# Slab's own attention: landmark scores as 64-row matmuls on two row tiles

**Profile.** The page is one execution under the profiler, slowest core; times in us unless marked ns, Lnnn a source line. Parts: engine busy times, 40 slices in busy tenths (PEclk is TensorE's granted clock), DMA queues, the critical chain, the costliest instruction groups (busy, mean ns, idle before and its releaser), DMA issues.

```text
span 712.1 us, 26981 instructions; the slowest of 8 cores (707.5 to 712.1 us)
## 1 busy us (share of the span) xinstructions
PE 650.4 (91%) x10289; PEld 527.8 (74%) x10289; DVE 586.2 (82%) x1480; ACT 540.8 (76%) x1172; POOL 463.1 (65%) x462
## 2 busy tenths in 40 slices
PE   0879989678999999999999999999999999999997
PEld 0546679457778888888888778888888878788686
DVE  4757366488999899998988899998899989999984
ACT  1704533367788999889998899988999888888765
POOL 1330081488886788877888878887788866666331
PEclk9957999899999999999999999999999999999999
DMA  6600010132243332253323522244222422222200
GB/s 179 128 13 2 2 32 5 60 90 72 73 125 90 98 92 62 77 146 98 98 63 83 156 76 77 61 112 129 76 76 63 120 62 61 62 62 62 61 6 15
DMA packets 41551, 53.87 MB, mean 76 GB/s; under 512 B 13012, under 2 KB 19154, under 8 KB 41426
## 3 DMA queue, kind: packets, MB, share of 16 engines
q1 hardware_dynamic: 41426, 52.17, 27.2%
HBM read 19.31 MB, written 0.33 MB: 28 GB/s over the span
## 4 chain that ended last, share of the span: by engine, by line
PE 69%; issue 4%; ACT 3%; DVE 3%; POOL 0%; DVEq 0%; ACTq 0%
PE psum L1577 9%; PE psum L1564 9%; PE psum L1486 8%; PE psum L1446 6%; PE psum L1455 6%; PE psum L1448 6%; PE psum L1447 5%; PE psum L1524 4%; PE psum L1462 3%; PE psum L1547 3%; PE psum L1536 2%; PE psum L1480 2%; PE psum L1617 1%; PE psum L1541 1%; PE psum L1599 1%
## 5 line engine op out<-in xcount | busy, mean ns | idle before, releaser
L1243 DVE TENSOR_TENSOR rc<-psum,tab 128x512 f32<-128x512 f32 x124 | 85.6, 691 | 21.1 <-ACT sq L1096 9.9
L1025 POOL TENSOR_TENSOR rc<-rc,rs 128x512 f32<-128x512 f32 x62 | 79.2, 1278 | 35.4 <-DVE rs L1243 35.4
L991 POOL TENSOR_TENSOR qkn<-rc,r 128x512 f32<-128x512 f32 x62 | 64.7, 1043 | 53.3 <-DVE r L1367 53.3
L1446 PE MATMUL psum<-wqkv_hi,xs_hi 128*128 128x512 f32 x186 | 85.5, 460 | 7.3 <-DVE rs L1243 5.8
L1243 DVE TENSOR_TENSOR rs<-psum,tab 128x512 f32<-128x512 f32 x124 | 84.3, 680 | 0.0
L997 POOL TENSOR_TENSOR rc<-rc,rs 128x512 f32<-128x512 f32 x62 | 79.5, 1283 | 0.3 <-DVE rs L1243 0.3
L1039 POOL TENSOR_TENSOR e<-e,rden 128x512 f32<-128x512 f32 x62 | 64.7, 1043 | 21.5 <-DVE rden L1334 21.5
L1313 DVE TENSOR_REDUCE ss<-sq 128x16 f32<-128x1024 f32 x62 | 75.0, 1209 | 0.0
L1448 PE MATMUL psum<-wqkv_hi,xs_lo 128*128 128x512 f32 x186 | 74.5, 401 | 0.0
L1447 PE MATMUL psum<-wqkv_lo,xs_hi 128*128 128x512 f32 x186 | 74.3, 399 | 0.0
L1133 ACT COPY pT<-psum 64x512 f32<-64x512 f32 x124 | 72.0, 580 | 0.9 <-PE psum L1536 0.2
(11 more groups left out here) (214 smaller groups left out, 1702.5 us busy)
## 6 DMA issues: line engine op xcount, KB each, us to landing
v<-vtok SPq DMA_DIRECT2D x186, 128.0 KB, 2.4
stage<-in_L_ffn_Wqkv SPq DMA_DIRECT2D x36, 256.0 KB, 3.7
v<-vtok SPq DMA_DIRECT2D x124, 64.0 KB, 2.0
wo_sb<-in_L_ffn_Wo SPq DMA_DIRECT2D x6, 512.0 KB, 6.7
w_sb<-in_L_ffn_W SPq DMA_DIRECT2D x6, 341.0 KB, 4.6
xtok<-in_hidden SPq DMA_DIRECT2D x2, 512.0 KB, 6.8
consts<-in_constants SPq DMA_DIRECT2D x1, 849.0 KB, 11.7
w_sb<-in_L_ffn_W SPq DMA_DIRECT2D x6, 128.0 KB
```

Source lines behind the costliest of these rows:

```text
L1025: nc.gpsimd.tensor_tensor(whole, whole, rs[:, u.half, 0, :, :, :].rearrange("p h f d -> p (h f d)"), ALU.add)\
L1243: last = nc.vector.tensor_tensor(out, by_head, tab[:, u.layer % 2, i, u.t:u.t + 1, :].rearrange("p t (f d) -> p t f d", f=2) .broadcast_to ...
L1446: nc.tensor.matmul(out_bank, xs_hi[:, u.slot, :], wqkv_hi[:, lb, c], start=True, stop=False)
```

**Starting point.**

- median of 3 runs: 713.34 us (712.68 to 714.94)
- the profiled execution's own time: 714.01 us
- its span on the profiled core (core 3): 712.1 us
- spans of the cores: 707.5 to 712.1 us
- TensorE busy with matmuls: 650.4 us (91%)
- VectorE busy: 586.2 us (82%)
- ScalarE busy: 540.8 us (76%)
- GpSimd busy: 463.1 us (65%)
- granted TensorE clock in the drain, 658 to 700 us: 1.00 of full speed
- matmul passes and weight loads of the changed line: 20 and 20, the first at 659.9 us

**Computes.**

```python
x = L0_attn_hidden_states                       # (2, 2048, 128)
xn = _layernorm(x)
x = x + _L0_attn_ref(xn, ...) + _L0_ffn_ref(xn, ...)   # Nystrom attention; 6 layers of local attention and FFN
...
# _L0_attn_ref: 16 heads of 8 features, 64 landmarks
sim1 = jnp.einsum('bhid,bhjd->bhij', q, k_l)    # queries against landmark keys: what the change touches
attn1 = jax.nn.softmax(sim1, axis=-1)
out = attn1 @ (attn2_inv @ (attn3 @ v))
```

**Change tried.** The two matmuls of `own_scores` read only the 64 rows in which their eight heads' keys are not zero: the first rows 0 to 63, the second rows 64 to 127, of `qTa` and of `klb`. `rows(c)` is `slice(64 * c, 64 * c + 64)`. Columns, banks, semaphores and the order of the work stay.

```diff
                         for c in range(2):
-                            last = nc.tensor.matmul(bA[c][:, :], qTa[:, t * P:(t + 1) * P],
-                                                    klb[:, c * UH:(c + 1) * UH, :].rearrange("p h m -> p (h m)"), start=True, stop=True)
+                            last = nc.tensor.matmul(bA[c][:, :], qTa[rows(c), t * P:(t + 1) * P],
+                                                    klb[rows(c), c * UH:(c + 1) * UH, :].rearrange("p h m -> p (h m)"), start=True, stop=True)
                         last.then_inc(d_s, 1)
```

**Estimate beforehand.** The prediction took TensorE to bound the kernel in the pipeline's drain: about 0.6 us saved a call, 3.0 us for five, less about 0.5 us lost, leaves about 2.5 us off 713.34: 710.8 us, 8 times in 10 between 709.4 and 713.1.

**After the run.** Change in run time: -0.18%.

| | before | after |
|---|---|---|
| median of 21 runs | 713.1 us | 712.4 us |
| ratio, 95% interval | | 0.9982 (0.9974 to 0.9989) |
| profiled execution: span of its slowest core | 712.1 us (core 3) | 710.8 us (core 0) |
| from the first own_scores to the last transposes of fin_turn | 49.54 us | 48.31 us |
| granted TensorE clock in that stretch | 1.00 | 1.00 |

Executions in which the cores of a die were disturbed count in the two medians, but not in the ratio and not in the single times given further down. The medians differ by 0.7 us. The ratio says 0.18% faster, 1.3 us of 713.1 (by its interval 0.8 to 1.9 us): a real gain, and within 0.3%.

A forecast was written before the change was run, and what follows sets the result against it.

The forecast's parts named there:

- the case that only the inner two passes overlap: In each own_scores call, only the middle two of four passes run side by side: 0.43 us saved, 2.15 us at most.
- Each pass keeps its length, and the gain comes from two row tiles side by side: In own_scores, a 512-column pass stays 0.43 us with fewer rows; only passes overlapping on the two row tiles save time.
- About 0.6 us a call, 3.0 us for five: Saving expected in own_scores, between 0.43 us a call (inner two passes overlap) and 0.86 (all four pair up).
- All five calls lie on the path, and only something like 0.5 us is lost: In the pipeline's drain, TensorE bounds through all five own_scores calls, 9.03 us together; about 2.5 us of gain reaches the end.
- a gain of 0.2 to 0.5 us: Part of the third own_scores call's saving expected to be kept, since own_weighted behind it needs ScalarE's copy ending at 675.38 us.
- The strongest case for slower: In own_scores, 64-row passes do not overlap and weight loads show: 0.1 us more for each of 20 passes, 715.3 us; slower 0.05.

**Why the time fell in the range and the gain was half of the forecast.**

The prediction gave 710.8 us (709.4 to 713.1), with 0.57 for a gain of over 0.3%. The median, 712.4 us, fell inside the range, but the gain was half of the 2.5 us forecast: 1.3 us, 0.18%. It fell within 0.3%, to which only 0.38 was given. The range reached from a gain of 0.2 us to one of 3.9, so that the time fell inside says little for the sum behind it. The prediction's 2.15 us for the case that only the inner two passes overlap is 0.301% of 713.34, just outside the 0.3% in which it was put, unless some of it is lost. The drain below is the stretch from the start of the first own_scores to the start of the last transposes; it took 49.54 us before and 48.31 after.

- **Each pass keeps its length, and the gain comes from two row tiles side by side.** Right. The row tiles are rows 0 to 63 and 64 to 127 of TensorE. A pass takes 0.43 us with 128 or 64 rows, and with both matmuls put on the same 64 rows a call took 1.91 us in place of 1.72, against 1.06 us on two tiles. The Trainium skill, "TensorE: Matmul & The Clock Gate", says in the table under "Why this matters for your kernels" that small matmuls whose slices lie in distinct row groups run concurrently, started at most 4 ns apart, and that a single matmul of 32 rows takes the time of one of 128. The trace agrees in kind, for 64 rows, with pairs 6 to 7 ns apart.
- **About 0.6 us a call, 3.0 us for five.** Right for the call, in part by luck, and too high for TensorE. A call went from 1.72 to 1.06 us (the second from 1.79). The guess lay between an overlap of the inner two passes, 0.43 us, and of all four, 0.86; in fact all four paired up, and 0.10 us in the first pass and 0.09 behind the last took part of it back. The passes beside the call lost 0.15 us more, 0.09 in front and 0.06 behind: counted with them, an undisturbed call gave 0.51 us. The prediction had no such cost in its sum.
- **All five calls lie on the path, and only something like 0.5 us is lost.** Wrong, and this is the step that failed. Of over 3 us, 1.2 arrived. The main cause: only two of the five calls, the second and the fourth, set the end. With those two alone put on two row tiles, the drain was 48.30 us, as with all five (48.31); with the other three alone, 49.54, as before; and with those three cut to 64 columns, 0.33 to 0.43 us each, and the others left at 128 rows, still 49.54. The two calls were 0.73 and 0.66 us shorter, 1.39 together; 1.24 arrived, and 0.15 went to the passes beside them.

Why the three don't count is in the traces. Behind the first call the second waits for VectorE, which has to subtract the maxima from the first tile's scores before their banks are written again. Before the change and after it:

```profile
663.29 1.22 DVE L1381 TENSOR_TENSOR p<-psum,m 128x1024 f32<-128x1024 f32 x1
664.66 1.96 PE L1599 MATMUL psum<-klb,qTa 128*128 128x512 f32 x4
...
663.17 1.23 DVE L1381 TENSOR_TENSOR p<-psum,m 128x1024 f32<-128x1024 f32 x1
664.54 1.13 PE L1599 MATMUL psum<-klb,qTa 64*128 64x512 f32 x4
```

Both times the second call starts 0.15 us behind the subtraction. VectorE, without idle time before it, had come to the first tile's scores at 662.04 us (before the change), 0.28 us after TensorE had gone on to its next matmul; so a shorter first call moved nothing. Besides, ScalarE's copy of the normalised x ended only 0.10 us before the value matmuls started, before the change and after. Behind the third call TensorE needs ScalarE's copy of the transposed probabilities. Here is ScalarE of the profiled core after the change, from the k copy, which waits for the transposes behind the second call, to that copy:

```profile
666.34 0.59 ACT L1140 COPY kb<-psum 128x512 f32<-128x512 f32 x1 [0.62 <-PE psum L1462]
666.95 1.28 ACT L1067 ACT_TABLE_LOAD   x1
668.24 0.87 ACT L1067 ACTIVATE ge<-psum,par 128x128 f32<-128x128 f32 x3
669.13 1.28 ACT L1071 ACT_TABLE_LOAD   x1
670.43 1.17 ACT L1133 COPY pT<-psum 64x512 f32<-64x512 f32 x2
671.62 0.59 ACT L1153 COPY oT<-psum 128x512 f32<-128x512 f32 x1
672.11 0.63 ACT L1100 ACTIVATE e<-e 128x512 f32<-128x512 f32 x1
672.64 1.05 ACT L1184 ACTIVATE p<-p 128x1024 f32<-128x1024 f32 x1
673.59 1.00 ACT L1189 COPY rc<-psum 128x1024 f32<-128x1024 f32 x1
```

It is one unbroken run from 666.34 to 674.59 us. It starts earlier when the second call ends earlier, so that call's gain passes through it. The third call, 672.98 us, comes too late to move it. Before the change the copy ended at 675.38 us and the matmul that needs it started at 675.53, after the change at 674.59 and 674.73: the same 0.15 us of handing over, with no room for a gain. The prediction saw this copy, took the third call to end at 675.57 us, 0.19 us later than the copy, and granted it a gain of 0.2 to 0.5 us. But 675.57 is where the chain of waits puts the modelled end of the call. By the starts of its passes the call was over at 673.69 + 1.72 = 675.41 us, and TensorE then waited 0.12 us for the copy: the third call got nothing. The fifth call stands beside VectorE:

```profile
679.97 1.23 DVE L1376 TENSOR_REDUCE m<-psum 128x16 f32<-128x1024 f32 x1 [0.85 <-PE psum L1599]
681.23 1.22 DVE L1381 TENSOR_TENSOR p<-psum,m 128x1024 f32<-128x1024 f32 x1
...
687.37 0.28 DVE L1267 BATCH_NORM_STATS2 stats<-psum 128x6 f32<-128x128 f32 x1
687.57 0.85 DVE L1259 SCALAR_TENSOR_TENSOR hb<-psum,par,ge 128x128 f32<-128x128 f32 x3
```

VectorE waits 0.85 us for the fourth call (1.51 us before) and then works with hardly a break until it has made hb, which ffn_out waits for. So the fourth call's end moves everything after it, and the fifth, at 684.12 us, moves nothing. From the start of the fourth call to the ffn_out matmuls behind the fifth it was 10.38 us before and 9.73 us after: 0.65 us, one call's gain, not two.

What misled was the chain of waits. It follows each matmul back to the one before it on TensorE as long as TensorE has no idle time there, and so it named all five calls, 9.03 us in all. Idle time is counted from modelled ends, which lie 0.16 us behind the moment at which the next pass can start (592 ns against 429 for 512 columns, 273 against 111 for 128); so it hid TensorE's wait for VectorE in front of the second call and that for ScalarE behind the third. Nor does it say that another engine ended about when TensorE did. The strongest case for slower, that the 64-row passes don't overlap, did not come; its price shows in the kernel with both matmuls on one tile, a drain 0.98 us longer than before, where the prediction had allowed 2.0.

**What to carry to other kernels.**

A chain of waits names one path; beside each piece that is to be shortened, read when the other inputs of its successors were ready, and count only the room up to the next of them. Read it from the starts of instructions, not from modelled ends. In this schedule, ordered by hand, there was no room at three places of five, and a saving counted once per run of another engine that it could start earlier, not once per instruction. Where totals vary by more than the effect, compare the distance between two instructions of the stretch that was changed; here it repeated to 0.02 us on most cores.

**What the hardware showed.**

- Two float32 matmuls of 64 rows on two row tiles, each of two passes, overlap completely: their passes start at 0, 6 to 7, 533 and 540 ns.
- A change from 128-row to 64-row matmuls and back cost 0.34 us in all around an undisturbed call. The pass in front started 0.20 us before the call, not 0.11; the first pass of the call took 533 ns, not some 430; the last took 520, not 429; and the second pass behind came 0.16 us after the first, not 0.11. Four passes on rows 0 to 63, which do not overlap, pay the same 0.34 us. Not only such a change costs: in the kernel before, the first pass of the first call took 534 ns too, with 128 rows, behind matmuls of 64 columns.
- Between 128-row matmuls, in the third call of the kernel before, the weight load started 0.11 us ahead of its pass, beside the transposes; before an undisturbed 64-row call it started 2 ns ahead. With both matmuls on rows 0 to 63 the second load began 0.11 us into the call, while the first pass on the same rows was running, and the two passes behind followed at 429 ns each. "TensorE: Matmul & The Clock Gate" of the Trainium skill says in Part 3, under "What overlaps and what doesn't", that a load overlaps with running matmuls only when the row group differs; that measurement differs from it, and decides. The sentence of the same part, under "The mechanism", that also lets a load be pulled ahead when it goes to the background weight buffer fits it.
